# A transformer block in 16-bit halves: the second feed-forward product moves from the 32-bit rounded type to float16 halves

## What was changed

`w2_h`, `w2_l`, `ff_h` and `ff_l` become float16. That needs two more scales, one for `ff_w2` and one for the gated activation, which is applied to the linear half of `ff_w1`; `D4` undoes both in the output. For them the first pass of the prologue also loads `ff_w2` (four chunks) and takes its maximum, and for each of the ten chunks of `ff_w1` GpSimd squares the scaled weights and TensorE sums the squares of each column (six matmuls against a column of ones). A few small VectorE steps work the scales out. The order of work in the pipeline is as before. The core of the diff:

```diff
@@ buffers @@
-        w2_h, w2_l = sb("w2_h", [P, NM, D], f32r), sb("w2_l", [P, NM, D], f32r)
+        w2_h, w2_l = sb("w2_h", [P, NM, D], f16), sb("w2_l", [P, NM, D], f16)
-        ff_h, ff_l = sb("ff_h", [P, 2, N], f32r), sb("ff_l", [P, 2, N], f32r)
+        ff_h, ff_l = sb("ff_h", [P, 2, N], f16), sb("ff_l", [P, 2, N], f16)
@@ order of the prologue's chunks @@
-        CHUNKS = [("ctx",) + c for c in CTXCH] + [("max",) + m for m in MATS]
+        CHUNKS = [("ctx",) + c for c in CTXCH] + [("w2max",) + c for c in W2CH] + [("max",) + m for m in MATS]
@@ GpSimd @@
+            for n in range(NPRE, N1):
+                if is_w1(n):
+                    k = w1_before(n)
+                    pool.wait_ge(scaled.sem, scaled.at(0, times_scaled(n + 1)))
+                    if k >= 2:
+                        pool.wait_ge(norm_done.sem, norm_done.at(0, k - 1))
+                    w = tmp[n % 2][:, 0:3 * CW]
+                    nc.gpsimd.tensor_tensor(sq[k % 2], w, w, ALU.mult).then_inc(squared.sem, 1)
...
-                nc.gpsimd.tensor_tensor(ff_l[:, m % 2], ff_g[:, m % 2], ff_h[:, m % 2].bitcast(f32),
+                nc.gpsimd.tensor_tensor(ff_l[:, m % 2], ff_g[:, m % 2], ff_h[:, m % 2],
                                         ALU.subtract).then_inc(ffl_done.sem, 1)
@@ ScalarE, prologue @@
                 if n >= 2:
                     act.wait_ge(stage_used.sem, stage_used.at(0, n - 1))
+                if n >= 2 and is_w1(n - 2):
+                    act.wait_ge(squared.sem, squared.at(0, w1_before(n - 1)))
...
-                    last = nc.scalar.activation(dst[:, 0:ch[2] * D], buf[:, 0:ch[2] * D], ACT.Copy)
+                    last = nc.scalar.activation(dst[:, 0:ch[2] * D], buf[:, 0:ch[2] * D], ACT.Copy,
+                                                scale=sc[:, S_W2:S_W2 + 1])
...
-                            g_ap = gb[:, 2 * ln, s:s + 1] if ch[0] == "max" else gs[:, ln, s:s + 1]
+                            row = 3 if name == "ff_w1" and ch[2] < FF else ln
+                            g_ap = gb[:, 2 * ln, s:s + 1] if ch[0] == "max" else gs[:, row, s:s + 1]
@@ TensorE, prologue, once per chunk behind the six matmuls it had @@
+                if is_w1(n):
+                    k = w1_before(n)
+                    pe.wait_ge(squared.sem, squared.at(0, k + 1))
+                    w = sq[k % 2].rearrange("p (s c) -> p s c", s=3)
+                    for u in range(2):
+                        for s in range(3):
+                            rows = P if s < 2 else 64
+                            last = mm(ps[:, 4, 2 * k + u:2 * k + u + 1], w[0:rows, s, u * P:(u + 1) * P],
+                                      ones[0:rows, 0:1], start=(s == 0), stop=(s == 2))
+                    last.then_inc(norm_done.sem, 1)
@@ VectorE, prologue @@
+                if ch[0] == "w2max":
+                    V.tensor_reduce(mx[:, MXCOL[n]:MXCOL[n] + 1], stage_buf(n)[:, 0:ch[2] * D], AX.X, ALU.max,
+                                    apply_absolute_value=True).then_inc(stage_used.sem, 1)
+                    continue
...
+                    dve.wait_ge(norm_done.sem, norm_done.at(0, w1_before(N1)))
+                    V.tensor_reduce(mx[:, MXCOL["norm"]:MXCOL["norm"] + 1], ps[:, 4, 0:2 * NM], AX.X, ALU.max)
...
+            put(T1, inverse(V_B), 32.0, inverse(V_B))
+            link(V.tensor_scalar(sc[:, T2:T2 + 1], inverse(V_N), 4.0 * D, sc[:, T1:T1 + 1], ALU.mult, ALU.add))
+            put(T1, sc[:, T2:T2 + 1], 1.0 / 32768, sc[:, S_W1:S_W1 + 1])
+            link(V.tensor_scalar(sc[:, T2:T2 + 1], sc[:, T1:T1 + 1], 1.0, None, ALU.max))
+            link(V.reciprocal(sc[:, T1:T1 + 1], sc[:, T2:T2 + 1]))
+            link(V.tensor_scalar(sc[:, T2:T2 + 1].bitcast(u32), sc[:, T1:T1 + 1].bitcast(u32), 0x7F800000, None,
+                                 ALU.bitwise_and))
+            put(S_A, sc[:, T2:T2 + 1], 1.0, sc[:, S_W1:S_W1 + 1])
+            link(V.reciprocal(sc[:, T1:T1 + 1], sc[:, S_A:S_A + 1]))
+            put(D4, inverse(S_W2), 1.0, sc[:, T1:T1 + 1])
...
-                V.tensor_tensor(wl, w, wh_read, ALU.subtract).then_inc(stage_used.sem, 1)
+                V.tensor_tensor(wl, w, wh, ALU.subtract).then_inc(stage_used.sem, 1)
@@ VectorE, output @@
-                V.scalar_tensor_tensor(out_sb[:], ps[:, 6:8, 0:D], sc[:, D3:D3 + 1], xb3[:],
+                V.scalar_tensor_tensor(out_sb[:], ps[:, 6:8, 0:D], sc[:, D4:D4 + 1], xb3[:],
                                        ALU.mult, ALU.add).then_inc(out_ready.sem, 1)
```

More of the change, by code:

```diff
@@ L41 @@
 NSTAGE = 3
+NMAX = 10
 STW = 3 * D
@@ L74, in xattn_block @@
         w1_h, w1_l = sb("w1_h", [P, 3, 2 * FF], f16), sb("w1_l", [P, 3, 2 * FF], f16)
-        w2_h, w2_l = sb("w2_h", [P, NM, D], f32r), sb("w2_l", [P, NM, D], f32r)
+        w2_h, w2_l = sb("w2_h", [P, NM, D], f16), sb("w2_l", [P, NM, D], f16)
         ident = sb("ident", [P, P], f32)
         sel = sb("sel", [NC * H, NC, 3 * P], bf16)
-        ones = sb("ones", [8, P], f32)
-        gs = sb("gs", [P, 3, 3], f32)
+        ones = sb("ones", [P, P], f32)
+        gs = sb("gs", [P, 4, 3], f32)
         gb = sb("gb", [P, 6, 3], f32)
@@ L85, in xattn_block @@
         mx = sb("mx", [P, 40], f32)
[L86 to L89, removed]
+        mxm = sb("mxm", [P, NMAX], f32)
+        mxr, mxd = sb("mxr", [NMAX, 4], f32), sb("mxd", [NMAX, NMAX], f32)
+        rp = sb("rp", [P, NMAX], f32)
+        sc = sb("sc", [P, 20], f32)
         c_quarter = sb("c_quarter", [NC * H, NC], f32)
@@ L144, in xattn_block @@
         ps_pv, ps_t0 = [ps_f1, ps[:, 4, :]], ps[:, 4:6, :].rearrange("p a b -> p (a b)")
-        (S_QKV, S_Q2, S_W1, S_KV2, S_CTX, S_O1, S_O2, E1, E2, D1, D2, D3, T0, T1, T2) = range(15)
+        (S_QKV, S_Q2, S_W1, S_KV2, S_CTX, S_O1, S_O2, S_W2, V_B, V_N,
+         S_A, E1, E2, D1, D2, D3, D4, T0, T1, T2) = range(20)
         x_loaded, c_loaded = Event("x_loaded", 16), Event("c_loaded", 32)
@@ L286, in xattn_block @@
                 "v2": (wkv2_h, wkv2_l, D), "o2_w": (wo2_h, wo2_l, 0), "o1_w": (wo1_h, wo1_l, 0)}
-        CHUNKS = [("ctx",) + c for c in CTXCH] + [("max",) + m for m in MATS]
+        CHUNKS = [("ctx",) + c for c in CTXCH] + [("w2max",) + c for c in W2CH] + [("max",) + m for m in MATS]
+        NPRE = len(CTXCH) + len(W2CH)
         CHUNKS += [("cut",) + m for m in MATS] + [("w2",) + c for c in W2CH]
-        N1 = len(CTXCH) + len(MATS)
+        N1 = NPRE + len(MATS)
         staged, vec_loaded = [Event(f"staged{k}", 16) for k in range(NSTAGE)], Event("vec_loaded", 16)
@@ L294, in xattn_block, with is_w1, w1_before @@
         scales_ready = Event("scales_ready", 1)
+        squared, norm_done = Event("squared", 1), Event("norm_done", 1)
+        sq = [x[:].rearrange("p a b -> p (a b)") for x in (xhat0, xhat12)]
+        def is_w1(n):
+            return CHUNKS[n][0] == "max" and CHUNKS[n][5] == S_W1
+        def w1_before(n):
+            return sum(1 for k in range(n) if is_w1(k))
         tmp = [stage[:, (NSTAGE + k) * STW:(NSTAGE + k + 1) * STW] for k in range(2)]
@@ L307, in chunk_dmas @@
                          t["ctx_768"][b:b + nb].rearrange("b j c -> j b c"))]
-            if ch[0] == "w2":
+            if ch[0] in ("w2", "w2max"):
                 _, s, ns = ch
@@ L347, in xattn_block @@
         MXCOL, MXGROUPS, col = {}, [], 0
-        for scale in (S_QKV, S_Q2, S_W1, S_KV2, S_CTX, S_O1, S_O2):
+        for scale in (S_QKV, S_Q2, S_W1, S_KV2, S_CTX, S_O1, S_O2, S_W2, V_B, V_N):
             first = col
             for n in range(N1):
-                if (scale == S_CTX) if CHUNKS[n][0] == "ctx" else (CHUNKS[n][5] == scale):
+                kind = CHUNKS[n][0]
+                if scale == (S_CTX if kind == "ctx" else S_W2 if kind == "w2max" else CHUNKS[n][5]):
                     MXCOL[n], col = col, col + 1
@@ L354, in xattn_block @@
                 MXCOL["qk" if scale == S_QKV else "q2"], col = col, col + 1
+            if scale == V_B:
+                MXCOL["cv"], MXCOL["b1"], col = col, col + 1, col + 2
+            if scale == V_N:
+                MXCOL["norm"], col = col, col + 1
             MXGROUPS.append((first, col))
@@ L567, in _ @@
             act.wait_ge(vec_loaded.sem, 16 * NVEC_LOADS)
-            for n in range(len(CTXCH), len(CHUNKS)):
+            for n in range(NPRE, len(CHUNKS)):
                 ch = CHUNKS[n]
@@ L726, in _ @@
             pe.wait_ge(vec_loaded.sem, 16 * NVEC_LOADS)
-            for n in range(len(CTXCH), len(CTXCH) + LNMATS):
+            for n in range(NPRE, NPRE + LNMATS):
                 _, _, _, cw, ln, _ = CHUNKS[n]
@@ L746, in _ @@
             pe.wait_ge(maxima.sem, maxima.at(0, 1))
-            mm(ps[0:8, 2, 0:P], mxm[:], ident[:], start=True, stop=True).then_inc(pro_pe.sem, 1)
+            mm(ps[0:NMAX, 2, 0:P], mxm[:], ident[:], start=True, stop=True).then_inc(pro_pe.sem, 1)
             pe.wait_ge(maxima.sem, maxima.at(0, 2))
-            mm(ps[:, 3, 0:8], ones[:], mxd[:], start=True, stop=True).then_inc(pro_pe.sem, 1)
```

(30 more changed lines are left out.)

## What the kernel has to compute

```python
D, H, CTX, FF_IN = 320, 20, 192, 1280
h1 = _ln(x, n1_g, n1_b)
x = _attn(h1, h1, q1, k1, v1, o1_w, o1_b, heads) + x
h2 = _ln(x, n2_g, n2_b)
x = _attn(h2, context, q2, k2, v2, o2_w, o2_b, heads) + x
h3 = _ln(x, n3_g, n3_b)
proj = h3 @ ff_w1 + ff_b1
a, g = jnp.split(proj, 2, axis=-1)
ff = a * jax.nn.gelu(g, approximate=False) @ ff_w2 + ff_b2
return ff + x
```

## Where the time went without the edit

| what | before |
|---|---|
| time, median of 3 runs (lowest to highest) | 5203.11 us (5201.62 to 5208.17) |
| profiled execution: its span | 5203.8 us |
| TensorE matmul (PE) busy | 4841.8 us, 93% |
| VectorE (DVE) busy | 3510.5 us, 67% |
| ScalarE (ACT) busy | 2292.2 us, 44% |
| GpSimd (POOL) busy | 1130.3 us, 22% |
| chain that ended last: PE, DVE, issue | 86%, 7%, 4% |
| of it the second feed-forward product (`ff2`, L966) | 13% |
| `ff2` matmuls, 3 x 1280: mean of each of the three passes | 361, 311, 306 ns |
| gelu, product, high half, low half of one tile | 566, 484, 415, 734 ns |

### One profiled run, no edit

The page is one execution under the profiler, slowest core; times in us unless marked ns, Lnnn a source line. Parts: engine busy times, 40 slices in busy tenths (PEclk is TensorE's granted clock), DMA queues, the critical chain, the costliest instruction groups (busy, mean ns, idle before and its releaser), DMA issues.

```text
span 5203.8 us, 129417 instructions
## 1 busy us (share of the span) xinstructions
PE 4841.8 (93%) x45770; PEld 3073.4 (59%) x45770; DVE 3510.5 (67%) x7300; ACT 2292.2 (44%) x3354; POOL 1130.3 (22%) x1285
## 2 busy tenths in 40 slices
PE   3489999999999999999999999999999999999998
PEld 3246665666665666566666666566556566656665
DVE  4667766676666676676766676667667667667662
ACT  2234444444444444444444444444444444444443
POOL 0012221222222222222222222222222222222222
PEclk9789999999999999999999999999999999999999
DMA  4211121121121111112112112112111112111210
GB/s 128 67 40 43 42 45 38 40 46 40 37 46 41 39 44 42 38 44 45 40 41 44 40 39 46 40 38 45 42 38 44 42 38 46 42 39 42 45 36 16
DMA packets 439625, 227.44 MB, mean 44 GB/s; under 512 B 145715, under 2 KB 439557, under 8 KB 439559
## 3 DMA queue, kind: packets, MB, share of 16 engines
q1 hardware_dynamic: 439559, 226.55, 19.3%
HBM read 47.23 MB, written 20.97 MB: 13 GB/s over the span
## 4 chain that ended last, share of the span: by engine, by line
PE 86%; DVE 7%; issue 4%; DMA 1%; ACT 1%; SPq 1%; DVEq 0%; POOL 0%; POOLq 0%; ACTq 0%
PE ps L770 51%; PE ps L966 13%; PE ps L881 7%; PE ps L810 3%; PE ps L764 3%; DVE m_q L1283 2%; PE ps L847 2%; PE ps L857 2%; PE ps L892 2%; PE ps L838 2%; PE ps L830 2%; DVE o_raw L1239 1%; PE ps L734 1%; DVE al L1211 1%; DVE qk_h L1222 1%
## 5 line engine op out<-in xcount | busy, mean ns | idle before, releaser
L524 POOL TENSOR_TENSOR ff_l<-ff_g,ff_h 128x256 fp32r<-128x256 f32 x640 | 469.8, 734 | 3003.8 <-ACT ff_h L673 2996.2
L770 PE MATMUL ps<-ah,w_h 128*128 128x256 f16 x3840 | 1060.2, 276 | 8.6 <-DVE ff_g L1320 2.4
L770 PE MATMUL ps<-ah,w_l 128*128 128x256 f16 (+1 forms) x3840 | 1056.5, 275 | 0.0
L664 ACT ACTIVATE ff_g<-ps,cvec,sc 128x256 f32<-128x256 f32 x640 | 362.4, 566 | 1360.0 <-PE ps L770 1360.0
L1275 DVE TENSOR_REDUCE m_q<-ps 128x4 f32<-128x1024 f32 x640 | 763.8, 1220 | 218.2 <-PE ps L810 218.1
L641 ACT ACTIVATE probs<-ps,sc 128x1024 f32<-128x1024 f32 x640 | 684.4, 1112 | 323.9 <-PE ps L847 323.8
L770 PE MATMUL ps<-al,w_h 128*128 128x256 f16 x2560 | 698.4, 273 | 0.0
L1320 DVE SCALAR_TENSOR_TENSOR ff_g<-ps,cvec,ff_g 128x256 f32<-128x256 f32 x640 | 310.0, 484 | 402.7 <-ACT ff_g L664 397.0
L770 PEld LDWEIGHTS ps<-ah,w_l 128*128 128x128 f16 (+1 forms) x3840 | 369.2, 96 | 299.6 <-issue 269.8
L770 PEld LDWEIGHTS ps<-ah,w_h 128*128 128x128 f16 x3840 | 373.6, 97 | 246.0 <-issue 77.3
L966 PE MATMUL ps<-w_h,ff_h 128*128 128x320 f32 x1280 | 461.6, 361 | 2.7 <-POOL ff_l L524 2.7
(11 more groups left out here) (162 smaller groups left out, 8997.4 us busy)
## 6 DMA issues: line engine op xcount, KB each, us to landing
o_c<-o_raw SPq DMA_DIRECT2D x128, 192.0 KB, 3.6
x_in<-in_x SPq DMA_DIRECT2D x64, 320.0 KB, 2.9
out<-out_sb SPq DMA_DIRECT2D x64, 320.0 KB, 2.3
o_c<-o_raw SPq DMA_DIRECT2D x128, 128.0 KB, 3.6
q<-qk_h SPq DMA_DIRECT2D x256, 48.0 KB, 2.0
k<-qk_h SPq DMA_DIRECT2D x256, 48.0 KB, 2.0
q<-q_h SPq DMA_DIRECT2D x256, 48.0 KB, 2.0
q<-qk_h SPq DMA_DIRECT2D x256, 32.0 KB, 1.9
```

Source lines behind the costliest of these rows:

```text
L524: nc.gpsimd.tensor_tensor(ff_l[:, m % 2], ff_g[:, m % 2], ff_h[:, m % 2].bitcast(f32), ALU.subtract).then_inc(ffl_done.sem, 1)
L664: nc.scalar.activation(ff_g[:, m % 2], ps_f1[:, N:2 * N], ACT.Gelu, scale=sc[:, D3:D3 + 1], bias=cvec[:, C_W1 + NM + m:C_W1 + NM + m + 1]) ...
L770: last = mm(dst, lhs, rhs, start=(n == 0), stop=(n == len(pairs) - 1))
```

## Timing with the edit

Change in run time: -1.6%.

| what | before | after |
|---|---|---|
| time, median (lowest to highest) | 5204.57 us (5201.62 to 5208.17, 4 runs) | 5119.1 us (5117.75 to 5119.84, 4 runs) |
| profiled execution: its span | 5203.8 us | 5118.0 us |
| mean granted TensorE clock (1 is full speed) | 0.972 | 0.981 |
| start of the first output instruction | 411.42 us | 446.12 us |
| matmuls of the second feed-forward product, mean of the three passes | 361, 311, 306 ns | 304, 299, 299 ns |

The ratio is 0.9835, 95% interval 0.9821 to 0.9848: 85 us, or 1.6%, faster. The range given, 5115 to 5177 us, holds it near its low end.

A forecast was written before the change was run, and what follows sets the result against it. The prediction took TensorE to bound the steady state, with the prologue wholly on the path. Its terms summed as 5203 - 90 + 31 = 5144 us; it predicted 5145 us, range 5115 to 5177.

The forecast's parts named there:

- The passes: Second feed-forward product: a call falls from 1.08 to 0.93 us, 640 calls give 95 us, of which 90 us counted.
- What a call is made of: Six matmuls of a second-product call: 179 ns each on the 32-bit rounded type, 155 ns each at the 16-bit pace.
- The prologue: Before the pipeline, wholly on the path: ff_w2 loads 8 us, norm matmuls 20, small VectorE steps 3; 31 us added.
- The branch with TensorE full: Prologue's ten ff_w1 chunks: if TensorE really is full, the added matmuls cost 29 us; otherwise near nothing; 20 taken.
- The strongest way to slower: Prologue chunks: scaling, squares and both matmul groups run serially, some 12 us a chunk, 90 us more, ending at 5212; slower 0.04.

## Review

### Why the prediction came out right, and what its sum lacked

**Main cause.** The kernel is 85 us faster since each call of the second feed-forward product (six matmuls, ten calls per batch element) takes 0.92 us of TensorE's time in place of 1.08, and TensorE bounds the steps of the pipeline: a step in which the granted clock stays full, here called undisturbed, went from 76.05 to 74.58 us, 85.3 us over the 58 full steps. Fewer and shorter stretches of half clock gave 30.6 us more, and the larger prologue took back 36.8 us by its end. With the types changed alone and the old prologue kept, the kernel took 5086.1 us, against 5209.19 for the kernel before on the same chip and 5119.1 for the kernel after.

**The passes: right.** The prediction took 0.148 us a call, from the pace of other float16 products in the same trace, and expected nearly all of it to reach the end. The step became shorter by 1.47 us, 0.147 for each of its ten calls: nothing was hidden behind other engines. Over the whole kernel that is about 92 us, if what the first and last, partly filled steps gained (2 and 4 us) is put down to it too; the prediction counted 90.

**What a call is made of: wrong in the reading, not in the sum.** The prediction spread the call evenly, 179 and 155 ns a pass. The starts of the first three of its six matmuls show otherwise. Before (timeline of TensorE: start us, us, what):

```profile
2613.40 0.42 PE L966 MATMUL ps<-w_h,ff_h 128*128 128x320 f32 x1
2613.65 0.31 PE L966 MATMUL ps<-w_h,ff_l 128*128 128x320 f32 x1
2613.80 0.30 PE L966 MATMUL ps<-w_l,ff_h 128*128 128x320 f32 x1
```

After, with the sixth and the start of the next product as well:

```profile
2614.18 0.31 PE L1006 MATMUL ps<-w_h,ff_h 128*128 128x320 f16 x1
2614.33 0.30 PE L1006 MATMUL ps<-w_h,ff_l 128*128 128x320 f16 x1
2614.46 0.30 PE L1006 MATMUL ps<-w_l,ff_h 128*128 128x320 f16 x1
...
2614.87 0.30 PE L1006 MATMUL ps<-w_l,ff_h 128*128 128x320 f16 x1
2615.10 0.61 PE L878 MATMUL ps<-ident,m_q 128*20 128x128 f32 x4
```

The second matmul follows the first after 0.25 us before and 0.15 after, the later ones at 0.15 and 0.14. So two thirds of the gain, 0.10 us, lie at the entry of the call, and only about 0.05 in the five later passes. The weight loads of the first pass (ns, min/median/max) fit this. Before:

```profile
L966 PEld LDWEIGHTS ps<-w_h,ff_h x1280: 186/187/193, 365.8 to 5199.4; 128*128 128x128 f32 x183
```

After:

```profile
L1006 PEld LDWEIGHTS ps<-w_h,ff_h x1280: 95/98/98, 402.0 to 5113.7; 128*128 128x128 f16 x183
```

A load takes 98 ns in place of 187. That the slower load holds up the second matmul is argued from these rows and was not tried by itself. The Trainium skill, "TensorE: Matmul & The Clock Gate", section "Weight-path perf modes — Fast Weight Load (FWL) and DoubleRow", says that the fast weight load is on for 128 weights whose type is not FP32; the trace agrees, with 98 against 187 ns for the same 128x128, if the rounded type, which it lists as f32 and the page does not name, counts as FP32. With eight of the sixty 32-bit passes of a step taken out of the middle of the calls, the step became 1.12 us shorter, 140 ns a pass and not 179, as the reading by starts asks.

**The prologue: right in kind, too small.** The prediction took 31 us: 8 for the loads of the feed-forward weights, 20 for the norm matmuls, which sum the squares, as a middle between 29 (TensorE full) and nothing (the issue of loads sets the pace), and 3 for the small steps. Measured were 7.2, 29.0 and 0.4, to the point where the weights begin to be cut; the new small steps do take 2.4 us more, but VectorE work that stood behind the matmuls before is now done beside them. The branch with TensorE full was the true one: the engine was busy without a gap from the first chunk to the last. Without the squares and the norm matmuls the stage in which TensorE works on the chunks went from 73.2 back to 44.0 us and the kernel from 5119.1 to 5095.64 us. The strongest way to slower, in which the scaling, the squares and the matmuls of a chunk run one after another at some 12 us a chunk, did not come about, since TensorE worked on the chunks without a gap; its terms add up to 5214 us, not to the 5212 given. The 7.2 us for the loads are sure to a few microseconds only: without the norm matmuls, but with the same loads, that stage began 9.8 us later than in the kernel before.

**The clock: no term for it.** The sum read the steps as if all were alike, with TensorE at work without a gap between the calls. That does not hold at the head of a step, where TensorE waits for VectorE, and the steps were not alike. Of the 58 full steps before, 17 were about 1.2 us longer and 17 about 2.3, each of these 34 with a stretch of granted clock 0.50 behind the pause of TensorE at its head. After, 23 are longer by about 1.2 us, none by 2.3. The extra time of the long steps fell from 60.0 to 29.4 us. These 30.6 us are more than the 26 by which the forecast of 5145 us was too high; the dearer prologue took some 6 back. Without them the kernel would have ended near 5150 us, close to the forecast. With them it ended 4 us inside the low end of the range, and no term of the prediction had put that end there: that the range held is in part luck. It is not the operand type that did it: with eight 32-bit passes fewer in a step the extra time was 10.4 us at a step of 74.93 us, against 60.0 at 76.05, and with ten float16 passes more it was 42.1 at 75.91, against 29.4 at 74.58. With either type the shorter step had less of it; but the amount did not follow from the length alone, and no rule found here would have given it ahead of the run.

### What to carry to other kernels

Price a change of operand type from the chain of waits over a whole call, beside a call of the new type with the same number of columns, and not from the mean duration of a matmul: six 320-column passes went from 1.08 to 0.92 us, mostly at the entry. In a prologue that everything waits for, work added to the engine that is already full costs its full time: 60 small matmuls, 29 us. Where the lengths of the steps come in two or three values, look at the granted clock behind the pauses before adding up: this kernel gained or lost 13 to 50 us of half-clock time by any of three changes of its step (the type, passes left out, passes added), and that share is not the merit of the change.

### What the runs showed of the hardware

The granted clock could fall without TensorE ever being idle for a whole microsecond: in the long step of before it was busy for 0.25, 0.43 and 0.92 of three microseconds, and the fall came right behind them, while it was fully busy again. Nearly the same pause, 0.33, 0.37 and 0.94, was followed by no fall in the step before that one. The granted clock has the two levels 1.00 and 0.50 there, 2.4 and 1.2 GHz. A stretch at 0.50 made its step 1.2 or 2.3 us longer.

An added float16 pass of 320 columns in the midst of a call cost 133 ns, which is 320 columns at 2.4 GHz. A call takes 0.92 - 6 x 0.133 = 0.12 us beyond its columns, and in the call shown most of it lies behind the last matmul, whose successor starts 0.23 us after it. A 32-bit rounded pass taken out of the same place gave back 140 ns: beyond the entry of a call the type is hardly slower.

Float32 matmuls with a 128x128 stationary operand and a single moving column took 2.92 us for six, or 487 ns each, at the full granted clock, more than three times a float16 pass with 320 columns. The loading of the stationary operand was busy nearly all of that time: 12.40 of 12.48 us in the rows of the kernel before.
